# A decoder layer's first attention job made in pieces, its key blocks written without transfers

**Profiler page.** How to read it: one execution, slowest core, us unless ns; L and a number is a source line. 1 busy time by engine, 2 the same in 40 slices (tenths; PEclk the granted TensorE clock), 3 DMA queues, 4 the chain that set the end, 5 groups by cost and what they waited for, 6 DMA issues and landing times.

```text
span 643.8 us, 29847 instructions
## 1 busy us (share of the span) xinstructions
PE 574.3 (89%) x12373; PEld 456.1 (71%) x12373; DVE 469.2 (73%) x1136; ACT 380.3 (59%) x759; POOL 262.4 (41%) x370
## 2 busy tenths in 40 slices
PE   3888899989999989799999989987699998999990
PEld 1556677767766766566766766665599998999990
DVE  4667788787878788779898989969865573343562
ACT  3545566656665666466667565543476666766750
POOL 6101111111122133246346475654347777754451
PEclk9799999999999999799999999987999999999995
DMA  4232413020100101001010100110123122332445
GB/s 130 68 106 66 129 36 106 28 85 4 48 4 19 40 13 32 26 16 53 13 45 32 36 20 28 36 35 11 43 75 89 56 88 76 110 99 66 134 143 175
DMA packets 45268, 38.98 MB, mean 61 GB/s; under 512 B 11553, under 2 KB 37729, under 8 KB 45137
## 3 DMA queue, kind: packets, MB, share of 16 engines
q1 hardware_dynamic: 36736, 24.22, 13.1%
q0 software_dynamic: 4320, 8.92, 4.2%
q10 hardware_dynamic: 4080, 3.93, 2.0%
HBM read 18.75 MB, written 12.01 MB: 48 GB/s over the span
## 4 chain that ended last, share of the span: by engine, by line
PE 63%; DVE 18%; issue 7%; POOL 6%; DMA 3%; ACT 3%; SPq 1%; POOLq 0%; DVEq 0%; ACTq 0%
PE ps_s L826 14%; PE ring L1207 9%; PE ring L834 7%; PE ring L1167 7%; PE ps_s L1195 6%; PE ring L1223 6%; DVE rmax L1395 5%; DVE shifted L1399 5%; PE ring L1066 3%; PE ps_s L1182 2%; PE ring L1075 2%; PE ring L1147 2%; DVE stats L1419 1%; PE ring L1143 1%; PE ring L816 1%
## 5 line engine op out<-in xcount | busy, mean ns | idle before, releaser
L1254 ACT ACTIVATE probsT<-ring 128x512 f32<-128x512 f32 x192 | 104.6, 594 | 132.9 <-PE ring L1207 132.3
L1395 DVE TENSOR_REDUCE rmax<-ps_s 128x16 f32<-128x1024 f32 x96 | 117.1, 1220 | 23.3 <-PE ps_s L1195 22.0
L1399 DVE TENSOR_TENSOR shifted<-ps_s,rmax 128x1024 f32<-128x1024 f32 x96 | 117.6, 1225 | 10.2 <-DVE rmax L1395 0.5
L1207 PEld LDWEIGHTS ring<-const,shifted 128*128 128x128 f32 x768 | 85.1, 144 | 42.9 <-issue 42.3
L1207 PE MATMUL ring<-const,shifted 128*128 128x128 f32 x768 | 108.8, 286 | 4.4 <-DVE room L1485 3.2
L1223 PEld LDWEIGHTS ring<-vbd,probsT 128*32 128x32 f32 x6144 | 63.9, 111 | 45.4 <-issue 28.3
L923 DVE TENSOR_TENSOR room<-room,ps_s 128x384 f32<-128x384 f32 x71 | 39.3, 554 | 76.0 <-PE ring L834 59.8
L790 POOL DMA_INDIRECT y_dram<-room x71 | 70.3, 990 | 53.0 <-DVE room L928 40.8
L1223 PE MATMUL ring<-vbd,probsT 128*32 128x18 f32 x6144 | 73.5, 187 | 10.4 <-issue 6.9
L826 PE MATMUL ps_s<-room 128*128 128x128 f32 x648 | 81.5, 276 | 1.3 <-issue 0.8
L826 PEld LDWEIGHTS ps_s<-room 128*128 128x128 f32 x648 | 76.7, 192 | 2.0 <-issue 1.5
(11 more groups left out here) (189 smaller groups left out, 926.8 us busy)
## 6 DMA issues: line engine op xcount, KB each, us to landing
room<-kS SPq DMA_DIRECT2D x96, 64.0 KB
room<-moved_dram SPq DMA_DIRECT2D x71, 65.0 KB, 1.9
room<-y_dram ACTq DMA_DIRECT2D x10, 256.0 KB, 3.2
room<-in_x SPq DMA_DIRECT2D x8, 256.0 KB, 3.5
cin<-in_ctx SPq DMA_DIRECT2D x8, 192.0 KB, 2.9
w_exp<-in_L_ffn_wg SPq DMA_DIRECT2D x8, 192.0 KB, 3.1
w_exp<-in_L_ffn_wu SPq DMA_DIRECT2D x8, 192.0 KB, 2.9
w_exp<-in_L_ffn_wd SPq DMA_DIRECT2D x8, 192.0 KB, 3.2
```

Of the source, the lines that this page charges most:

```text
L1207: last = nc.tensor.transpose(ring[u.bank][:, k * P:(k + 1) * P], flat[:, c:c + P], ident)
L1254: nc.scalar.activation(probsT[p % 2][:, 4 * g:4 * g + 4, :], ring[u.bank][:].rearrange("p (k c) -> p k c", c=P), ACT.Exp, scale=SCALE)\
L1395: V.reduce_max(rmax[p % 2][:].rearrange("p (g k) -> p g k", g=GROUPS), ps_s, AX.X).then_inc(rmax_ready, 1)
L1399: V.tensor_tensor(shifted[p % 2][:].rearrange("p (g k) s -> p g k s", g=GROUPS), ps_s, rmax[p % 2][:].rearrange("p (g k) -> p g k", g=GROU ...
```

**Old kernel.**

| | before |
|---|---|
| device time, median of 3 runs | 647.15 us (640.95 to 647.58) |
| the profiled execution's own time | 645.74 us |
| its span in the trace | 643.8 us |
| busy share PE, DVE, ACT, POOL | 89%, 73%, 59%, 41% |
| first matmul starts | 7.11 us |
| first projections start | 11.22 us |
| weight casts on VectorE | 14.20 to 17.81 us |
| first scores end, first maximum starts | 18.68, 18.70 us |
| TensorE busy, of the 17.70 us up to 17.70 | 6.22 us |

**Computes.**

```python
x = x + self_attn(_layernorm(x))            # causal, 16 heads of 8, no biases
x = x + cross_attn(_layernorm(x), ctx_768)  # not causal, then relu(out @ W1 + b1) @ W2 + b2
z = _layernorm(x)
h = z + rotary_attn(_rmsnorm(z, g1))        # causal, with rotary embedding
x = x + h + moe(_rmsnorm(h, g2))            # 8 experts, top 2, hidden 384
```

```python
scores = jnp.einsum('bhqd,bhkd->bhqk', q, k)   # q, k: x @ W, 16 heads of 8
scores = jnp.where(causal, scores, -inf)
attn = jax.nn.softmax(scores, axis=-1)
out = jnp.einsum('bhqk,bhkd->bhqd', attn, v)
```

**Change tried.** The first tile's statistics are followed by the second's, its rows are normalised on VectorE instead of ScalarE, and the first 128 tokens (`xT0`, `k0`, `q0`) are transposed and projected by themselves, the other 384 after them. Job 0's key blocks are written from PSUM by VectorE (`k0`) and ScalarE (`k`), four copies each, times a column of the constants that is 1 in the slot's rows and 0 elsewhere; no transfers and no clearing of these blocks are left. The constants load in two parts, the out-projection's weights apart from the others (`wT` transposes them later). GpSimd clears the value blocks ahead of the first layer norm instead of after it. The casts of the other weights go from before the first pair into the walk (`casts` after pair 1 of job 0), `turn` and `rotate` one pair later. Apart from that, semaphores count accordingly.

```diff
 BANKS = 4
 
 
-C_ID, C_ROT, C_LOW, C_COS, C_SIN, C_MASK, C_IOTA, C_BLK = 0, 128, 256, 384, 448, 512, 640, 648
+C_ID, C_MASK, C_SLOT, C_FIRST, C_ROT, C_LOW, C_COS, C_SIN, C_IOTA, C_BLK = 0, 128, 256, 260, 260, 388, 516, 580, 644, 652
 C_ROW = C_BLK + BLOCKS
 C_PAD = C_ROW + 2 * SUBS
 C_NEXT = C_PAD + EXPERTS + DUMMIES
 C_ALL = C_NEXT + SEGMENTS
-N_FIRST_LOADS, N_LOADS = 3, 18
+N_FIRST_LOADS, N_LOADS = 2, 19
 MOVED = 2 * SUB * 16
 BUFFER_OF = [t % 2 for t in range(TILES - 2)] + [2, 0]
 EARLIER = [BUFFER_OF[:t].count(BUFFER_OF[t]) for t in range(TILES)]
...
                 for (n, p), items in MOVES_AT.items() for name, job in items}
 CHOICE = ("c0", "c1", "c2")
 TABLES_A, TABLES_B = ("ta0", "ta1", "ta2"), ("tb0", "tb1", "tb2", "tb3", "tb4")
-SETUP_AT = {(0, 1): ("turn",), (0, 2): ("rotate",)}
+SETUP_AT = {(0, 0): ("wT",), (0, 1): ("casts",), (0, 2): ("turn",), (0, 3): ("rotate",)}
 SECOND_AT = {(0, 1): ("xT",), (1, 0): ("k",), (1, 1): ("q",), (2, 0): ("v",)}
 BEFORE_LAST = {(1, 0): ("oT",), (2, 1): ("wo", "st2")}
 TABLES_AT = {(N_JOBS - 2, SUB - 1): "ta0", (N_JOBS - 1, 0): "ta1"}
-NOT_ON_PE = ("st", "ap", "ap3", "st2", "ap2", "pl", "w1") + CHOICE + MOVES + TABLES_A + TABLES_B
+NOT_ON_PE = ("casts", "st", "ap", "ap3", "st2", "ap2", "pl", "w1") + CHOICE + MOVES + TABLES_A + TABLES_B
 
 
 def steps_at(n, p, place):
...
 
 def first_rows():
 
-    yield from (("st", 0), ("ap", 0), ("xT", 0))
+    yield from (("st", 0), ("st", 1), ("ap", 0), ("xT0", 0), ("xT", 0))
 
 
 def first_keys():
 
-    yield from (("k", 0), ("q", 0))
+    yield from (("k0", 0), ("q0", 0), ("k", 0))
 
 
 def first_values():
 
-    yield from (("v", 0), ("st", 1), ("ap", 1))
+    yield from (("q", 0), ("v", 0), ("ap", 1))
 
 
 def first_steps():
...
 
 
 USES, NORMS, TURNS = count_uses()
+def keys_spread(n):
+
+    return 16 * SLOTS * (n // 2 + n % 2)
+
+
 THIRDS = {m: 0 for m in range(-1, len(NORMS) + 1)}
 for (name, n), m in NORMS.items():
     if name == "st" and KIND_OF[n] == ROTARY:
...
             sp.dma_start(cin[t % 2][:], c_t[t]).then_inc(ctx_loaded[t % 2], 16)
 
         first = [(w_given[:, 0:3, :], a["L0_attn_in_proj_weight"].rearrange("(k p) e -> p k e", p=P)),
-                 (const[:], a["const"]), (w_given[:, 3, :], a["L0_attn_out_proj_weight"])]
+                 (const[:, 0:C_FIRST], a["const"][:, 0:C_FIRST])]
         assert len(first) == N_FIRST_LOADS
         load_x(0)
         for dst, src in first:
             sp.dma_start(dst, src).then_inc(first_loaded, 16)
         load_x(1)
-        loads = [(w_given_f[:, 0, :], a["L0_ffn_wq"]), (w_given_f[:, 1, :], a["L0_ffn_wk"]),
+        load_x(2)
+        sp.dma_start(w_given[:, 3, :], a["L0_attn_out_proj_weight"]).then_inc(out_loaded, 16)
+        loads = [(const[:, C_FIRST:], a["const"][:, C_FIRST:]),
+                 (w_given_f[:, 0, :], a["L0_ffn_wq"]), (w_given_f[:, 1, :], a["L0_ffn_wk"]),
                  (w_f[:, 2, :], a["L0_ffn_wv"]), (w_f[:, 5, :], a["L0_ffn_wo"])]
         loads += [(cols[:, 5:6], column("L0_ffn_g1")), (cols[:, 6:7], column("L0_ffn_g2"))]
         loads += [(w_x[:, 0, :], a["L0_xattn_Wq"]), (w_x[0:CE, 1, :], a["L0_xattn_Wk"]),
...
         def spread_keys(n):
 
             r = n % 2
-            if n < 2:
-                sp.wait_ge(keys_cleared[r], 2 - r)
+            if n == 1:
+                sp.wait_ge(keys_cleared, 1)
             else:
                 sp.wait_ge(scores_ready, SUB * (n - 1))
             if KIND_OF[n] == ROTARY:
...
                 piece = sp.dma_start(down, a["L0_ffn_wd"][e].rearrange("(k p) e -> p k e", p=P))
             piece.then_inc(experts_loaded, 16)
 
-        spread_keys(0)
-        load_x(2)
         load_x(3)
         spread_keys(1)
         for t in range(4, TILES):
...
         def setup_first():
 
             pe.wait_ge(first_loaded, 16 * N_FIRST_LOADS)
-            for k in range(4):
+            for k in range(3):
                 last = nc.tensor.transpose(setup[:, k, :], w_given[:, k, :], ident)
             last.then_inc(setup_filled, 1)
 
-        def transposes(ps_g, src, rows=P):
-            for s in range(SUB):
+        def transposes(ps_g, src, rows=P, subs=range(SUB)):
+            for s in subs:
                 last = nc.tensor.transpose(ps_g[0:rows, s * P:(s + 1) * P], src[:, s, :], ident)
             return last
 
...
                 pe.wait_ge(normed, NORMS["st2", n])
             elif name == "cT":
                 pe.wait_ge(ctx_loaded[t % 2], 16 * (t // 2 + 1))
+            elif name == "xT0":
+                pe.wait_ge(normed_first, 1)
+            elif name in ("k0", "q0"):
+                drained(used("xT0", 0))
+            elif name == "wT":
+                pe.wait_ge(out_loaded, 16)
             elif name == "turn":
                 pe.wait_ge(weights_loaded, 16 * N_LOADS)
                 pe.wait_ge(const_ready, 1)
...
             if (name, t) == ("kr", 0):
                 drained(used("rotate", 0))
             free(u)
-            if name == "xT":
-                last = transposes(ps_g, xh)
+            if name == "xT0":
+                last = transposes(ps_g, xh, subs=range(1))
+            elif name == "xT":
+                last = transposes(ps_g, xh, subs=range(1 if n == 0 else 0, SUB))
+            elif name in ("k0", "q0"):
+                last = mm(ps_g[:, 0:P], w_a[:, 1 if name == "k0" else 0, :], xT[:, 0:P], start=True, stop=True)
+            elif name == "wT":
+                last = nc.tensor.transpose(ps_g[:, 0:P], w_given[:, 3, :], ident)
             elif name == "cT":
                 last = transposes(ps_g, cin[t % 2], CE)
             elif name == "turn":
...
                 w = {(SELF, "q"): w_a[:, 0, :], (SELF, "k"): w_a[:, 1, :], (CROSS, "q"): w_xqk[:, 0, :],
                      (CROSS, "k"): w_xqk[0:CE, 1, :], (ROTARY, "q"): w_f[:, 0, :], (ROTARY, "k"): w_f[:, 1, :],
                      (ROTARY, "qr"): w_f[:, 3, :], (ROTARY, "kr"): w_f[:, 4, :]}[kind, name]
-                last = mm(ps_g[:], w, (cT if kind == CROSS and name == "k" else xT)[:], start=True, stop=True)
+                some = slice(P if n == 0 else 0, TILE)
+                last = mm(ps_g[:, some], w, (cT if kind == CROSS and name == "k" else xT)[:, some], start=True, stop=True)
             last.then_inc(ring_filled, 1)
 
         def scores(n, p):
...
                             mm(ps_s[SEQ * b:SEQ * b + SEQ, g, :, keys], identb[some, at:at + SEQ],
                                maskb[some, half, keys].unsqueeze(1).broadcast_to([ROWS, SLOTS, SEQ - QUARTER * half]),
                                start=(half == 0), stop=False)
-            if p == 0:
-                pe.wait_ge(kbd_loaded[r], 16 * SLOTS * (n // 2 + 1))
+            if pair == 0:
+                drained(used("k0", 0))
+                drained(used("q0", 0))
+            elif pair == 1:
+                drained(used("k", 0))
+                drained(used("q", 0))
+            elif p == 0:
+                pe.wait_ge(kbd_loaded[r], keys_spread(n))
                 if KIND_OF[n] == ROTARY:
                     pe.wait_ge(q_rotated, TILE_OF[n] + 1)
                 else:
...
                 last = nc.scalar.activation(hn[BUFFER_OF[t]][:, s, :], hres[:, s, :], ACT.Copy, scale=rstd[m % 2][:, s:s + 1])
             last.then_inc(normed, 1)
 
+        def first_out(name):
+
+            u = used(name, 0)
+            act.wait_ge(ring_filled, u.filled())
+            ps_g = ring[u.bank]
+            if name == "xT0":
+                last = nc.scalar.activation(xT[:, 0:P], ps_g[:, 0:P], ACT.Copy)
+            elif name == "wT":
+                last = nc.scalar.activation(w_a[:, 3, :], ps_g[:, 0:P], ACT.Copy)
+            elif name == "q":
+                last = nc.scalar.activation(qT[0][:, P:], ps_g[:, P:], ACT.Copy)
+            elif name == "q0":
+                last = nc.scalar.activation(qT[0][:, 0:P], ps_g[:, 0:P], ACT.Copy)
+            else:
+                for k in range(SLOTS):
+                    last = nc.scalar.activation(kbd[0][:, k, P:], ps_g[:, P:], ACT.Copy,
+                                                scale=const[:, C_SLOT + k:C_SLOT + k + 1])
+            last.then_inc(ring_drained[u.bank], 1)
+
         def values_out(u, n):
+            if n == 0:
+                act.wait_ge(pool_const, 1)
             act.wait_ge(ring_filled, u.filled())
             v = vbd[n % 2][:].rearrange("p (k c) -> p k c", c=2 * (D + 1))
             ps = ring[u.bank][:].rearrange("p (k c) -> p k c", c=D)
...
 
         act.wait_ge(small_ready, 1)
         nc.scalar.activation(warm[:], small[:, 0:1], ACT.Exp)
-        act.wait_ge(x_loaded[0], 16)
-        first = first_steps()
-        for name, n in first:
-            use(name, n)
-            if name == "ap":
-                break
         act.wait_ge(setup_filled, 1)
         given = banks[:, 2, :].rearrange("p (k c) -> p k c", c=P)
         for k in range(2):
             nc.scalar.activation(in_slots(w_a[:, k, :]), by_slot(given[:, k, :]), ACT.Copy)
```

(72 more changed lines are left out.)

**Outcome.** The kernel now needs 1.3% less time.

The changed kernel takes 638.53 us (median of 22 runs, 629.43 to 650.03), the kernel before 646.58 us (22 runs, 640.95 to 649.90). The two medians differ by 8.05 us (1.2%) and the means by 6.7 us (1.0%). The ratio is 0.9866 with a 95% interval of 0.9835 to 0.9896: faster by 1.0 to 1.3%, clear of the noise. The profiled execution took 634.21 us with a span of 632.3, so its trace, 11.5 us shorter than that of before, shows one of the shorter executions.

What follows compares the result with a forecast made beforehand. The prediction took latency, one chain from start to first scores, as the bound where the change acts: 6.2 us earlier there, less 0.6 us given back, makes 647.15 - 5.6 = 641.5 us, range 636.5 to 647.

Steps and rivals of the forecast that it cites:

- the larger chance (0.60): Whole kernel: chance given to a time within 1% of before; faster by over 1% had 0.34, slower 0.06.
- the one argued: From start to first scores: the change takes value-buffer clearing and key transfers out of the latency chain and shortens the rest.
- The sum ahead of the first scores: From layer norm factors at 7.14 us, six summed steps end the first scores near 12.5 instead of 18.68, 6.2 us earlier.
- The normalising: Ahead of the first scores: normalising four blocks on VectorE takes 1.0 us.
- the transposes: Ahead of the small projections: three transposes take 0.85 us, where four took 1.11.
- the wait for the second tile's statistics: After the layer norm's factors are ready: about 0.9 us because VectorE first takes the second tile's statistics.
- The two small projections: Ahead of the first scores: two projections of 128 columns take 0.5 us, a quarter of 2.06.
- The masked copies: Between small projections and first scores: four masked copies of keys add 1.2 us to the chain.
- The clearing by GpSimd: Start of the kernel: first transposed rows wait for GpSimd's clearing of value buffers; the change removes it from the chain.
- a cost of 0.6 us: Job 0: 0.6 us given back for ScalarE's four remaining key copies (about 1.3 us more) and the moved weight casts.
- The rest should simply start 5.6 us earlier: Program after the first scores: a long chain of jobs in the same order, starting 5.6 us earlier, 647.15 to 641.5.
- The strongest way to slower: Early pairs: later loads and TensorE's issue gaps hold them, nothing gained, 3.6 us of casts join the chain, about 651 us.

**Why the prediction came out as it did.**

The time, 638.53 us, lies in the range given (636.5 to 647) and 3 us under the value forecast (641.5), on the right side; the larger chance (0.60) had gone to a change within 1%, and the measured one is a little more. The main cause is the one argued: the first scores no longer wait for key transfers. VectorE's maximum over the first pair's scores starts at 13.72 us instead of 18.70. With the transfers and the clearing of their blocks put back alone, and the rest of the change kept, TensorE waited 3.98 us for the last of them, the first maximum started at 18.07 and the kernel took 645.9 us, 7.4 us more. The size was composed differently from the forecast, and that it came out so near is partly luck: the head start was smaller than forecast, and a gap that no term of the sum held went as well.

**The sum ahead of the first scores was too good by about a microsecond.** I forecast that they end near 12.5 us, 6.2 us earlier; they ended at 13.58, 5.1 us earlier. The normalising (1.0 forecast, 1.08 in the trace) and the transposes (0.85, 0.90) were right; the wait for the second tile's statistics (0.9) was 1.25 us, from 7.02, when the factors are ready, to 8.27, as the second tile's rows land only at 6.96. The step that failed is TensorE's work behind the transposes. The two small projections, counted with 0.5 us, took 0.85: I read the 2.06 us of two matmuls before as two projections; it was the two matmuls of the key projection alone. And I left out that the keys of the other 384 tokens stand ahead of the first scores in TensorE's program (1.45 us). The masked copies, which I counted with 1.2 us, took 1.12 but ran beside those and cost nothing. The three slips partly cancel.

**The clearing by GpSimd was named as a part of the chain, and was worth little.** In the kernel before the transposes ended at 10.10 us and their copy started at 10.48, so taking the clearing away could bring no more than 0.4 us there, although the chain of waits showed it with 2.16 us and more.

**Taking back any one of three parts loses most of the gain.** The transfers are the first. Without the pieces (all 512 tokens projected at once) the first maximum started at 17.25 us and the kernel took 644.7 us; with the casts of the other weights back ahead of the first pair, 17.02 us and 645.7 us. The casts' old place cost nothing before, as they ended at 17.81 us and the scores, which had waited for keys, at 18.68; with the keys early they would have been on the path, waiting for weights that land at 15.45. So moving them, which I booked as a cost of 0.6 us together with the longer key copies, saved 3.3 us at the first maximum and cost about 0.25 us. But what a later first maximum costs in the end hangs on the gaps told below: with the casts first and a later burst of loads spread over the jobs, the first maximum started at 17.03 us all the same and the kernel took 640.5 us. That burst was not spread in the kernels without the pieces or with the transfers. Nor were the other loads' new order and the normalising on VectorE put back alone.

**"The rest should simply start 5.6 us earlier" is the step that failed most.** The lead grew from 4.98 us at the first maximum to 9.31 at the first of job 1, pair (1,0). 2.53 us of that come at one gap: the kernel before has TensorE stand still for 2.51 us in the first scores of job 1, just after fifteen of sixteen matmuls, until 1.5 us after a packet of its instruction queue, which moved from 37.73 to 38.66 us. The same packet moved in the changed kernel from 27.42 to 29.10 us and no gap followed. I had named such gaps only as a reason why the time might not fall.

What that gap hangs on was tested. It belongs to TensorE's instruction supply. The queue brings 101 packets of 16 KB, and the trace of the kernel before holds 25,836 instructions of TensorE, those of its sequencer included: 256 a packet. The Trainium skill says in "Runtime: NRT & Kernel Launch", section "Instruction fetch mechanics", that an engine's sequencer fetches its program in blocks of 256 instructions through a DMA queue of its own while it executes, and that this is mostly hidden; by the packets the size agrees, while that it is hidden does not hold for the first two jobs here. The counts show it too. From the first scores to the end of job 1, TensorE's gaps of over 0.4 us that no semaphore explains begin, in all eight traces, after 705, 961, 1473 or 1729 of its instructions, which lie multiples of 256 apart. The one after 961 is there in six traces (0.45 to 5.67 us), whether scores stand at that place or, without the pieces, a transpose. The packet for it starts after TensorE has passed 705: 0.8 to 1.7 us after it in the changed kernel, in the same without the burst and in the one with key transfers, which have no gap after 961 or one of 0.45 us; 3.5 to 7.3 us after it in the five others, which have 1.66 to 5.67 us.

A burst of loads (the rows of tiles 4 to 7 and two context tiles, issued together) makes the gap longer: with the casts first it was 5.67 us, with the same casts and the burst spread over the jobs 1.66 us, the packet starting at 33.7 instead of 36.2 us. But the burst is not all of it: spread in the kernel before, it left a gap of 1.70 us at the same matmul and no measurable gain (0.9974, interval 0.9937 to 1.0011). In the two kernels that have the gap after 961 though the burst is spread, the packet started 3.5 us after TensorE had passed 705, and no other transfer started meanwhile. Nor does the program decide it, as TensorE's code with the casts first is that of the changed kernel, nor an early first maximum alone: with key transfers it was at 18.07 us, and the gap was 0.45. What makes the fetch late without a burst was not settled.

The rest of the lead is smaller steps: 1.80 us in pairs 1 to 3 of job 0. Over the first of these the kernel before shows a granted clock of 0.56 (17.7 to 21.2 us) after TensorE had waited 2.55 us for keys, the changed kernel 1.00. After job 6 the lead moves between 7.4 and 11.3 us, mainly by two steps. The kernel before waited 1.3 us for a context tile at 133 us, where the other seven traces have 2.0 to 2.4 (the changed kernel 2.3, and then 3.4 us at a granted clock of 0.50). And it has a 2.1-us gap at 418.66, which four other traces have after the same count of instructions (1.7 to 2.0 us) and the changed kernel's has not. How often each comes in a kernel can't be said from one trace each. The medians' 8.05 us are consistent with the 5.0 us and a good part of what followed by job 1.

The strongest way to slower, that early pairs are held by later loads and TensorE's gaps, which would not move, did not come: the gaps moved too.

**What to carry to other kernels.**

Ahead of the first full-speed stage, everything is a chain: take out the slowest link, then look at what was hidden beside it, for its turn comes next (here the casts and the width of the first projection, each worth over 3 us of the first maximum once the transfers were gone). Read an engine's program in its order: work that the next result doesn't need can still stand in front of it (here 1.45 us). And where a dense stretch of small matmuls meets a burst of loads, look at when the instruction packets land; a shift of a few microseconds in front can remove or make a gap as large as itself.

**What was not expected of the hardware.**

TensorE's instruction fetches can come late by several microseconds in a program that runs straight through. The gaps begin at places 256 instructions or a multiple of that apart, and TensorE went on 1.2 to 1.6 us after the packet was in (as at 40.14 after 38.66, 38.84 after 37.38, 41.59 after 40.34).

A gap can be paid twice: after the one of 5.67 us the granted clock was 0.50 until 45.1 us, after the one of 3.40 us from 37.0 to 40.5; after those of 2.51 and 1.66 us it stayed at 1.00. The clock was also low without such a gap, 0.65 from 21.2 to 24 us in the changed kernel with spread loads, where the changed kernel itself had 1.00. And a clock of 1.00 in a view can mean that nothing is recorded: with keys by transfer the records begin at 20.8 us, and ahead of that two matmuls took 1.65 us where the changed kernel has 0.91.
